# A two-layer graph network on one core: biases and the candidate kept in PSUM, step 2 reordered, and three of four look-ups moved ahead

## The chip, the cores and the metric

One Trainium2 chip, of which the program uses one core. The metric is the device time of one execution in microseconds. Engines are called PE (TensorE), DVE (VectorE), ACT (ScalarE), POOL (GpSimd) and SP (SyncE, which here only issues DMAs).

## The reference

Nodes: 50000 rows of 128 floats. Edges: 25000, sorted by destination. Two graph layers run one after the other, each followed by a layer norm with a residual.

```python
# layer 0
diffs = x[dst] - x[src]
ef = diffs + relu(concat([diffs, e_feat]) @ W_edge + b_edge)
maxes = segment_max(ef, dst, n)               # -inf -> 0
y = x + relu(concat([x, maxes]) @ W_mlp + b_mlp)
x1 = layernorm(x + y)
# layer 1, three steps
h = x1
for _ in range(3):
    t = einsum('nd,kod->kno', h, W_et) + b_et[:, None, :]      # 4 kinds
    a = segment_sum(t[etypes, src], dst, n)
    r, z = sigmoid(ir + hr), sigmoid(iz + hz)
    n = tanh(in_ + r * hn)                    # gi = a @ W_ih.T + b_ih, gh = h @ W_hh.T + b_hh
    h = (1 - z) * n + z * h
gate = sigmoid(concat([h, x1]) @ i_w.T + i_b)
out = layernorm(x1 + gate * (h @ j_w.T + j_b))
```

## The kernel before

A tile is 512 rows (4 chunks of 128). There are 98 node tiles in two streams and 49 edge tiles. The work comes in four stages.

The **first half** treats every node as if it had no incoming edge (so a = 0), runs both layers for it and writes its output row; beside that, one edge tile per round goes through layer 0 (running_max is the segment max as a scan). A round is two node tiles and one edge tile. POOL's `body` gives, in a fixed order: eight indirect gathers of x rows for the edge tile, five `rstd` (each two small tensor ops, a pow and a product, from DVE's moments to the scale and shift that ACT applies), and six places (`place(k, 0)` to `place(k, 5)`). A place is an indirect DMA that serves the second half: first 196 `locate`, which scatter to `where` the row in which the last edge of a destination stands, then `find`, the look-up of an edge's source in `where`, which gives `at_all`. FINDS lists the look-ups done here: all four columns of the first 3 tiles, and 2 of the 4 columns (FOUND_COLUMNS) of the others, 104 in all. The other 92 are done by POOL in step 0.

**Steps 0, 1 and 2** are the three steps of layer 1 for rows that have incoming edges. Each edge tile: four indirect gathers of state rows by `at_all` (POOL), transpose (PE), split in a high and a low part (`high_g` on ACT, `low_g` on DVE), four messages (one per edge type) on PE, `evict` on ACT, which adds the bias of the type, `lay` on DVE, a copy_predicated that picks by type, `running_sum` (the segment sum as a scan), split again (`high_a`, `low_a`), gates. `product3` is three matmuls of the split parts. DVE makes t1, t2, keep, m, next_h; ACT makes the sigmoids and the tanh (`candidate`). Before, evict writes the kinds 1 to 3 into the SBUF tiles `kept`, t2 writes the SBUF tile `n_`, and tanh, m and next_h work on `n_`. Steps 0 and 1 store the new rows and state; step 2 adds the last layer: `final_i`, `final_j` on PE, `gate`, `gated`, `output`, `moments`, `variance`, `rstd` on POOL (one pow), `shift`, `out_rows`, and four indirect scatters of output rows.

The order on each engine is written out by hand in `edge_round` (steps 0 and 1) and `last_round` (step 2). In round k the letters stand for tiles: p = k-1, i = k, n = k+1, a = k+2 (after the change POOL's rounds have also o = k-2). Engines meet only through semaphores, so an engine runs ahead by its own order until a wait holds it. PSUM banks that are not fixed to one use are handed round by the list SPARE: a bank's next use waits until the op named for its last use is done.

## Time and profile before

| | us |
|---|---|
| median of three runs | 3247.1 |
| the three runs | 3199.17, 4304.2, 3247.1 |
| profiled execution, its own time | 3199.92 |
| its span | 3197.8 |
| PE, DVE, ACT, POOL busy | 2930.7, 2733.8, 2323.9, 2322.0 |
| first half, step 0, step 1, step 2 | 1600.8, 459.7, 429.3, 708.0 |

The span runs from the first to the last instruction. Stage ends are where DVE clears the carry of the sum (line 1505). A duration in the profile includes the end of an instruction in which the next one has already started, so the pitch of two starts can be shorter than a duration. In groups and in the timeline the number behind a bar or in brackets is idle time of the engine ahead of the instruction and what ended it; "issue" is idle time for which the profile shows no wait. The mean granted clock of PE was 0.982 of full speed.

### The profile page before, as it was taken

Reading aid. Unit: us, or ns where it says so; the run is one execution under the profiler, and the core shown is the slowest. Engines: PE = TensorE matmul, PEld = TensorE weight load, DVE = VectorE, ACT = ScalarE, POOL = GpSimd, SP = SyncE. Lnnn points to the kernel's source line nnn. Section 1 sums busy time; section 2 is a strip of 40 time slices with the busy share of each in tenths; the row PEclk is TensorE's granted clock in tenths of the full one; section 3 lists DMA queues with packets and bytes.
Section 4 is the critical chain, followed back from the end, with each engine's and each line's share of the span. In section 5 each row is a group of like instructions: output and inputs, shape, how many; then the busy total and the mean of one; then the engine's idle time right before and its main releaser. Section 6 shows DMA issues by size and latency. Waiting matters only on the chain. (4 is left out here: it accounts for less than half of the span.)

```text
span 3197.8 us, 64188 instructions
## 1 busy us (share of the span) xinstructions
PE 2930.7 (92%) x15190; PEld 2190.1 (68%) x15190; DVE 2733.8 (85%) x6069; ACT 2323.9 (73%) x4363; POOL 2322.0 (73%) x2606
## 2 busy tenths in 40 slices
PE   4999999999999999999979999799999688888886
PEld 3777777777777777777657777577777466666664
DVE  5999898989898989989869999699999577777775
ACT  3888888888888888888757777577777355555554
POOL 5777777777777777777677777467664477777775
PEclk9999999999999999999989999899999899999998
DMA  3444454545444344434345555456555344443332
GB/s 70 126 125 124 124 131 115 141 112 135 120 126 129 118 128 124 127 120 135 112 114 155 159 155 156 135 144 170 168 165 158 103 119 118 118 118 109 119 114 73
DMA packets 366639, 408.51 MB, mean 128 GB/s; under 512 B 55067, under 2 KB 237889, under 8 KB 366422
## 3 DMA queue, kind: packets, MB, share of 16 engines
q1 hardware_dynamic: 316374, 332.96, 33.6%
q0 software_dynamic: 50176, 74.63, 11.9%
q14 instruction: 66, 0.54, 0.1%
q8 instruction: 23, 0.38, 0.1%
HBM read 216.99 MB, written 193.15 MB: 128 GB/s over the span
## 5 line engine op out<-in xcount | busy, mean ns | idle before, releaser
L1188 POOL DMA_INDIRECT g<-table,at_all x588 | 723.5, 1230 | 315.8 <-issue 162.0
L125 PE MATMUL bank<-h,wt 128*128 128x512 f32 x882 | 414.0, 596 | 0.0
L1363 DVE COPY_PREDICATED msg<-mask,kept 128x512 f32<-128x512 uint8 x441 | 324.6, 736 | 57.7 <-ACT msg L1258 41.3
L1258 ACT ACTIVATE kept<-bank,bs 128x512 f32<-128x512 f32 x441 | 286.4, 687 | 14.4 <-PE bank L133 10.6
L503 POOL DMA_INDIRECT where<-rows_all,last_all x196 | 213.0, 1087 | 106.5 <-issue 84.7
L703 DVE SCALAR_TENSOR_TENSOR bank<-bank,bs,r 128x512 f32<-128x512 f32 x294 | 219.4, 746 | 81.8 <-ACT r L559 81.8
L1205 POOL DMA_INDIRECT out_rows<-for,last_all x196 | 219.8, 1122 | 77.8 <-issue 62.7
L125 PE MATMUL bank<-x1T,wt 128*128 128x512 f32 x588 | 270.4, 596 | 0.7 <-ACT x1T L554 0.7
L497 POOL DMA_INDIRECT xd<-x_rows,dst_all x196 | 215.0, 1097 | 70.7 <-issue 70.7
L160 PE MATMUL bank<-wt,h 128*128 128x128 f32 x1568 | 254.6, 275 | 0.0
L131 PE MATMUL bank<-g_hi,w_hi 128*128 128x512 f32 x588 | 241.9, 411 | 11.2 <-DVE g_lo L1351 8.8
L160 PEld LDWEIGHTS bank<-wt,h 128*128 128x128 f32 x1568 | 229.5, 192 | 22.9 <-issue 16.1
L564 ACT ACTIVATE z<-bank,brz 128x512 f32<-128x512 f32 x294 | 201.1, 684 | 59.6 <-PE bank L125 51.5
L497 POOL DMA_INDIRECT xs<-x_rows,src_all x196 | 198.6, 1013 | 59.8 <-issue 59.8
L125 PEld LDWEIGHTS bank<-h,wt 128*128 128x128 f32 x882 | 156.3, 191 | 121.6 <-issue 117.2
L132 PE MATMUL bank<-g_lo,w_hi 128*128 128x512 f32 x588 | 235.6, 401 | 0.0
L133 PE MATMUL bank<-g_hi,w_lo 128*128 128x512 f32 x588 | 235.0, 400 | 0.0
L1286 ACT ACTIVATE ez<-bank,brz 128x512 f32<-128x512 f32 x147 | 101.4, 690 | 180.3 <-PE bank L133 178.7
L149 PE MATMUL bank<-ident,g 128*128 128x128 f32 x588 | 95.9, 287 | 146.5 <-DMA g<-table,at_all 146.5
L559 ACT ACTIVATE r<-bank,brz 128x512 f32<-128x512 f32 x294 | 201.9, 687 | 25.8 <-PE bank L125 25.7
L1246 ACT ACTIVATE g_hi<-bank 128x512 fp32r<-128x512 f32 x147 | 88.0, 598 | 181.2 <-PE bank L149 181.2
L569 ACT ACTIVATE bank<-bank,bs 128x512 f32<-128x512 f32 x294 | 193.7, 659 | 26.1 <-DVE bank L703 24.1
(157 smaller groups left out, 9219.5 us busy)
## 6 DMA issues: line engine op xcount, KB each, us to landing
table<-hr SPq DMA_DIRECT2D x196, 256.0 KB, 3.5
h<-state SPq DMA_DIRECT2D x147, 256.0 KB
mask<-mask_d SPq DMA_DIRECT2D x147, 192.0 KB
xr<-x_rows SPq DMA_DIRECT2D x98, 256.0 KB, 3.0
table<-x1r SPq DMA_DIRECT2D x98, 256.0 KB, 4.7
out_rows<-or SPq DMA_DIRECT2D x98, 256.0 KB, 3.0
state<-new_h SPq DMA_DIRECT2D x98, 256.0 KB
table<-hrow SPq DMA_DIRECT2D x98, 256.0 KB
```

The lines of the kernel that those rows point to most:

```text
L125: return nc.tensor.matmul(o, w(name, rows), operand, start=first, stop=last)
L131: nc.tensor.matmul(bank[:, :], w_hi[:, k:k + P], hi[:, :], start=first, stop=False)
L132: nc.tensor.matmul(bank[:, :], w_hi[:, k:k + P], lo[:, :], start=False, stop=False)
L133: return nc.tensor.matmul(bank[:, :], w_lo[:, k:k + P], hi[:, :], start=False, stop=last)
L160: mm = nc.tensor.matmul(bank[:, c * P:(c + 1) * P], operand[:, c * P:(c + 1) * P], w(name), start=False, stop=(c, n) == (CH - 1, len(terms ...
L497: nc.gpsimd.indirect_dma_start(out=to[t.par][:, c, :], out_offset=None, in_=x[:, :], in_offset=bass.IndirectOffsetOnAxis(ap=column(rows_of ...
L503: nc.gpsimd.indirect_dma_start(out=where[:, :], out_offset=bass.IndirectOffsetOnAxis(ap=last_all[:, n:n + 1], axis=0), in_=rows_all[:, n:n ...
L703: nc.vector.scalar_tensor_tensor(gate_bank[u][2][:, :], gate_bank[u][2][:, :], b("hh_n"), r_[u][:, :], ALU.add, ALU.mult).then_inc(t1_read ...
L1188: nc.gpsimd.indirect_dma_start(out=g[u][:, c, :], out_offset=None, in_=tables[s][:, :], in_offset=bass.IndirectOffsetOnAxis(ap=column(at_a ...
L1205: nc.gpsimd.indirect_dma_start(out=out[:, :], in_=or_[t.par][:, c, :], in_offset=None, out_offset=bass.IndirectOffsetOnAxis(ap=column(last ...
L1258: nc.scalar.activation(to[:, :], spare(f"t{kind}", t)[:, :], ACT.Identity, bias=b(f"et{kind}")).then_inc(e_ready, 1)
L1363: nc.vector.copy_predicated(msg[t.par][:, :], mask[t.par][:, kind - 1, :], kept[kind - 1][:, :]).then_inc(laid, 1)
```

## The change

- The first half makes three of four look-ups of a tile: FOUND_COLUMNS is 3, and a seventh place ends POOL's round. Step 0 makes one look-up per tile.
- `evict` of kinds 1 to 3 adds the bias in the message's own PSUM bank, and `lay` reads it there; `kept` and `n_` are gone. t2, tanh and m work in the bank of the candidate's product, and next_h reads it. The banks are therefore released later: t1 to t3 by `laid`, the candidate's by h_ready.
- Steps 0 and 1: PE and ACT take kind 0 ahead of kind 1; SP stores rows ahead of its loads; POOL's gathers and look-up have another order; DVE's t1 moves over the seam of the round.
- Step 2 has a new order on every engine: final_i and final_j for tile p early in the round, the DVE chain as shown, POOL with four gathers, three scatters of a tile one older than before, rstd, and the last scatter.

```diff
-        FOUND_COLUMNS = 2
+        FOUND_COLUMNS = 3
...
-                    PLACES = 6
+                    PLACES = 7
...
                         place(k, 5)
+                        place(k, 6)
...
-                for k in range(-2, ET + 1):
-                    body(*stages(0, k))
-            MESSAGE_OF_STEP = [[1, 0, 2, 3], [1, 0, 2, 3]]
-            EVICT_OF_STEP = [[1, 0, 2, 3], [1, 0, 2, 3]]
+                for k in range(-2, ET + 2):
+                    i = Tile(0, k)
+                    body(*[t if t.exists() else None for t in (i + (-2), i + (-1), i, i + 1, i + 2)])
+            MESSAGE_OF_STEP = [[0, 1, 2, 3], [1, 0, 2, 3]]
+            EVICT_OF_STEP = [[0, 1, 2, 3], [1, 0, 2, 3]]
...
                         ("g", 1, (g_lo_ready, 1, n0, 0)),
-                        ("t1", 1, (e_ready, KT, n0, 0)),
-                        ("t0", 1, (e_ready, KT, n0, 1)),
-                        ("t2", 1, (e_ready, KT, n0, 2)),
-                        ("t3", 1, (e_ready, KT, n0, 3)),
+                        ("t0", 1, (e_ready, KT, n0, 0)),
+                        ("t1", 1, (laid, 3, n0, 0)),
+                        ("t2", 1, (laid, 3, n0, 1)),
+                        ("t3", 1, (laid, 3, n0, 2)),
...
                         ("hn", 0, (t1_ready, 1, n0, 0)),
-                        ("in", 0, (t2_ready, 1, n0, 0)),
+                        ("i", -1, (gate_ready, 1, 0, 0)),
+                        ("j", -1, (yo_ready, 1, 0, 0)),
+                        ("t1", 1, (laid, 3, n0, 0)),
                         ("t0", 1, (e_ready, KT, n0, 1)),
+                        ("in", 0, (h_ready, 1, n0, 0)),
+                        ("t2", 1, (laid, 3, n0, 1)),
+                        ("t3", 1, (laid, 3, n0, 2)),
...
                         def edge_round(p, i, n, a):              # SP
+                            store_rows(p)
                             load_aux(a)
                             load_h(a)
                             store_state(i)
-                            store_rows(p)
                         def last_round(p, i, n, a):
-                            load_x1(i)
-                            load_h(a)
-                            load_aux(a)
+                            load_aux(n)
+                            load_h(i)
+                            load_x1(p)
...
-                        def edge_round(p, i, n, a):              # POOL
+                        def edge_round(o, p, i, n, a):
+                            find(a, 3)
                             gather(n, 3, first=False)
-                            find(a, 2)
+                            gather(n, 0, first=False)
+                            gather(n, 2, first=False)
+                            gather(a, 1, first=True)
+                        def last_round(o, p, i, n, a):
                             gather(a, 2, first=True)
-                            find(a, 3)
                             gather(a, 0, first=False)
                             gather(a, 1, first=False)
-                        def last_round(p, i, n, a):
-                            gather(a, 3, first=True)
+                            gather(a, 3, first=False)
+                            scatter(o, 2, first=True)
+                            scatter(o, 0, first=False)
+                            scatter(o, 3, first=False)
                             rstd(p)
-                            gather(a, 0, first=False)
-                            gather(a, 2, first=False)
-                            gather(a, 1, first=False)
-                            scatter(p, 1, first=True)
-                            scatter(p, 0, first=False)
-                            scatter(p, 3, first=False)
-                            scatter(p, 2, first=False)
+                            scatter(o, 1, first=False)
...
                                 else:                            # ACT, evict
-                                    freed(act, laid, 3 * (n0 + t.n - 1) + kind)
-                                    to = kept[kind - 1]
+                                    to = bank
...
                             gate(p)                              # ACT, last_round
                             high_g(n)
                             reset_gate(i)
-                            update_gate(i)
                             evict(n, 1)
                             evict(n, 0)
+                            update_gate(i)
+                            evict(n, 2)
                             candidate(i)
-                            evict(n, 2)
                             evict(n, 3)
                             out_rows(p)
                             high_a(n)
...
-                                nc.vector.tensor_tensor(n_[t.par][:, :], in_bank(t)[:, :], t1_[t.par][:, :], ALU.add).then_inc(t2_ready, 1)
+                                bank = in_bank(t)
+                                nc.vector.tensor_tensor(bank[:, :], bank[:, :], t1_[t.par][:, :], ALU.add).then_inc(t2_ready, 1)
...
+                        def last_round(p, i, n, a):              # DVE, the new order
+                            gated(p)
+                            low_g(n)
+                            output(p)
                             t1(i)
-                        def last_round(p, i, n, a):
-                            next_h(p)
-                            lay(i, 3)
-                            running_sum(i)
-                            low_a(i)
-                            gated(p)
-                            output(p)
-                            low_g(n)
                             moments(p)
-                            t1(i)
+                            t2(i)
                             variance(p)
-                            t2(i)
+                            lay(n, 1)
                             keep(i)
-                            lay(n, 1)
+                            lay(n, 2)
+                            m(i)
+                            lay(n, 3)
+                            next_h(i)
                             shift(p)
-                            m(i)
-                            lay(n, 2)
+                            running_sum(n)
+                            low_a(n)
...
                         def last_round(p, i, n, a):              # PE
                             transpose_g(n)
+                            update_of_h(i)
                             candidate_of_h(i)
+                            final_i(p)
+                            final_j(p)
                             reset_of_a(i)
-                            candidate_of_a(i)
                             update_of_a(i)
                             message(n, 1)
                             message(n, 0)
+                            candidate_of_a(i)
                             message(n, 2)
                             message(n, 3)
                             reset_of_h(n)
-                            update_of_h(n)
-                            final_i(i)
-                            final_j(i)
```

## Rows read from the trace of the kernel before

**Rows 1.** Busy time of each engine by stage, in us with counts.
```profile
0.00:1600.80 1600.80, 1549.38 (x8673) 1138.87 (x8673) 1415.94 (x3764) 1315.28 (x2599) 1207.83 (x1681) 1.00 0.44 122
1600.80:2060.50 459.70, 406.12 (x1862) 316.86 (x1862) 407.27 (x590) 315.46 (x539) 341.61 (x288) 0.97 0.53 147
2060.50:2489.80 429.30, 404.93 (x1862) 313.96 (x1862) 395.82 (x590) 312.15 (x539) 268.86 (x196) 0.97 0.56 157
2489.80:3197.80 708.00, 570.27 (x2793) 420.42 (x2793) 514.76 (x1128) 381.03 (x686) 503.69 (x441) 0.96 0.38 110
```

**Rows 2.** First and last start of one DVE op per tile: first half, steps 0, 1, 2.
```profile
L801 DVE SCALAR_TENSOR_TENSOR ey<-bank,xd x49: 682/684/692, 72.1 to 1581.0; 128x512 f32<-128x512 f32 x49
...
L1351 DVE TENSOR_TENSOR g_lo<-bank,g_hi x49: 672/692/694, 1611.8 to 2037.2; 128x512 fp32r<-128x512 f32 x49
...
L1351 DVE TENSOR_TENSOR g_lo<-bank,g_hi x49: 664/676/692, 2071.7 to 2466.5; 128x512 fp32r<-128x512 f32 x49
...
L1351 DVE TENSOR_TENSOR g_lo<-bank,g_hi x49: 680/692/693, 2503.5 to 3155.4; 128x512 fp32r<-128x512 f32 x49
```

**Rows 3.** Groups of POOL, 300 to 1500 us (busy, mean ns; idle before).
```profile
L503 POOL DMA_INDIRECT where<-rows_all,last_all x138 | 150.6, 1091 | 61.0 <-issue 61.0
...
L482 POOL TENSOR_SCALAR ve_x<-mv_x 128x4 f32<-128x4 f32 x76 | 29.6, 390 | 27.7 <-DVE mv_x L695 27.0
...
L483 POOL TENSOR_SCALAR nm_x<-mv_x 128x4 f32<-128x4 f32 x76 | 17.3, 228 | 6.0
```

**Rows 4.** Timeline of POOL, one place behind another (start, us).
```profile
735.75 0.97 POOL L503 DMA_INDIRECT where<-rows_all,last_all  x1 [0.30 <-issue]
```

**Rows 5.** Groups of POOL in step 0, 1650 to 2000 us.
```profile
L1188 POOL DMA_INDIRECT g<-table,at_all x158 | 181.0, 1146 | 48.1 <-issue 42.0 <-DMA at_all<-where,src_all 6.1
L1196 POOL DMA_INDIRECT at_all<-where,src_all x79 | 98.9, 1252 | 24.1 <-issue 23.5 <-DMA at_all<-where,src_all 0.6
```

**Rows 6.** Waits in step 0 (1650 to 2000) and step 1 (2090 to 2440).
```profile
PE bank L149 <- DMA g<-table,at_all: 28.8, 37, 5.6
...
POOL g L1188 <- PE bank L149: 65.6, 33, 2.5
```

**Rows 7.** Groups of POOL in step 2, 2600 to 3100 us.
```profile
L1188 POOL DMA_INDIRECT g<-table,at_all x147 | 175.3, 1193 | 40.7 <-issue 40.4 <-ACT for L1313 0.3
L1205 POOL DMA_INDIRECT out_rows<-for,last_all x148 | 167.9, 1135 | 52.4 <-issue 49.6 <-ACT for L1313 2.8
L1214 POOL TENSOR_TENSOR frs<-fve,minus_half 128x4 f32<-128x4 f32 x36 | 38.8, 1077 | 25.4 <-DVE fve L1464 25.1
```

**Rows 8.** Gathers and scatters of the whole run: shortest, median, longest ns.
```profile
L1188 POOL DMA_INDIRECT g<-table,at_all x588: 996/1112/3377, 1601.9 to 3148.3; - x196
...
L1205 POOL DMA_INDIRECT out_rows<-for,last_all x196: 978/987/1807, 2534.1 to 3188.6; - x196
```

**Rows 9.** Groups of DVE: m in the first half (300 to 1300) and in step 1 (2090 to 2440).
```profile
L717 DVE SCALAR_TENSOR_TENSOR bank<-z,bank 128x512 f32<-128x512 f32 x191 | 131.5, 688 | 0.0
...
L1414 DVE SCALAR_TENSOR_TENSOR en<-ez,en 128x512 f32<-128x512 f32 x43 | 29.2, 680 | 0.0
```

**Rows 10.** Timeline of step 2: final products, norm, DVE's chain.
```profile
2807.76 0.39 PE L139 MATMUL bank<-brows,ones 128*128 128x512 bf16 x1 [0.58 <-DVE new_h L1428]
...
2811.22 0.69 DVE L1435 TENSOR_TENSOR bank<-bank,fgate 128x512 f32<-128x512 f32 x1
...
2814.39 0.86 DVE L1451 BATCH_NORM_STATS2 fst<-fyo 128x6 f32<-128x128 f32 x4
...
2815.73 0.72 DVE L1393 SCALAR_TENSOR_TENSOR et<-bank,bs,er 128x512 f32<-128x512 f32 x1
...
2819.03 0.68 DVE L1414 SCALAR_TENSOR_TENSOR en<-ez,en 128x512 f32<-128x512 f32 x1
2819.63 0.72 DVE L1363 COPY_PREDICATED msg<-mask,kept 128x512 f32<-128x512 uint8 x1
```

**Rows 11.** Landings of the transfers of the state tables (h is loaded from them).
```profile
DMA to landing us min/median/max: 2.0/3.5/7.6
```

More of the change, by code:

```diff
@@ L1001, in build @@
             g_hi, g_lo, a_hi, a_lo, h_hi, h_lo = (two(n, cols, F32R) for n in ("g_hi", "g_lo", "a_hi", "a_lo", "eh_hi", "eh_lo"))
-            msg, a, r_, z_, t1_, n_, new_h = (two(n, cols) for n in ("msg", "a", "er_", "ez_", "et1_", "en_", "new_h"))
-            kept = [sbo(f"kept{k}", cols) for k in range(1, KT)]
+            msg, a, r_, z_, t1_, new_h = (two(n, cols) for n in ("msg", "a", "er_", "ez_", "et1_", "new_h"))
             zh_ = sbo("ezh_", cols)
@@ L1250, in evict @@
                                 act.wait_ge(t_full, KT * (n0 + t.n) + message_place[kind] + 1)
+                                bank = spare(f"t{kind}", t)
                                 if kind == 0:
@@ L1255, in evict @@
                                 else:
-                                    freed(act, laid, 3 * (n0 + t.n - 1) + kind)
-                                    to = kept[kind - 1]
-                                nc.scalar.activation(to[:, :], spare(f"t{kind}", t)[:, :], ACT.Identity,
-                                                     bias=b(f"et{kind}")).then_inc(e_ready, 1)
+                                    to = bank
+                                nc.scalar.activation(to[:, :], bank[:, :], ACT.Identity, bias=b(f"et{kind}")).then_inc(e_ready, 1)
                         def high_a(t):
@@ L1290, in candidate @@
                                 act.wait_ge(t2_ready, n0 + t.n + 1)
-                                nc.scalar.activation(n_[t.par][:, :], n_[t.par][:, :], ACT.Tanh, bias=b("ih_n")).then_inc(n_ready, 1)
+                                bank = in_bank(t)
+                                nc.scalar.activation(bank[:, :], bank[:, :], ACT.Tanh, bias=b("ih_n")).then_inc(n_ready, 1)
                         def h_rows(t):
@@ L1322, in edge_round @@
                             high_a(i)
+                            evict(n, 0)
                             evict(n, 1)
-                            evict(n, 0)
                             evict(n, 2)
@@ L1363, in lay @@
                                 nc.vector.copy_predicated(msg[t.par][:, :], mask[t.par][:, kind - 1, :],
-                                                          kept[kind - 1][:, :]).then_inc(laid, 1)
+                                                          spare(f"t{kind}", t)[:, :]).then_inc(laid, 1)
                         def running_sum(t):
@@ L1399, in t2 @@
                                 v.wait_ge(t1_ready, n0 + t.n + 1)
-                                freed(v, h_ready, n0 + t.n - 1)
-                                nc.vector.tensor_tensor(n_[t.par][:, :], in_bank(t)[:, :], t1_[t.par][:, :], ALU.add).then_inc(t2_ready, 1)
+                                bank = in_bank(t)
+                                nc.vector.tensor_tensor(bank[:, :], bank[:, :], t1_[t.par][:, :], ALU.add).then_inc(t2_ready, 1)
                         def keep(t):
@@ L1413, in m @@
                                 v.wait_ge(z_ready, n0 + t.n + 1)
-                                nc.vector.scalar_tensor_tensor(n_[t.par][:, :], z_[t.par][:, :], 1.0, n_[t.par][:, :],
+                                bank = in_bank(t)
+                                nc.vector.scalar_tensor_tensor(bank[:, :], z_[t.par][:, :], 1.0, bank[:, :],
                                                                ALU.subtract, ALU.mult).then_inc(m_ready, 1)
@@ L1473, in edge_round @@
                         def edge_round(p, i, n, a):
+                            t1(p)
                             lay(i, 3)
@@ L1579, in candidate_of_a @@
                                     bank = in_bank(t)
-                                    freed(pe, t2_ready, n0 + t.n)
+                                    freed(pe, h_ready, n0 + t.n)
                                 product3(bank, "ih_n", a_hi[t.par], a_lo[t.par], True, True).then_inc(in_full, 1)
@@ L1605, in edge_round @@
                             update_of_a(p)
+                            message(n, 0)
                             message(n, 1)
-                            message(n, 0)
                             message(n, 2)
```

7 lines of the change are left out of this document (1 added, 6 removed).

## The prediction

> **What bounds the kernel now.** I read the page's slices first and then asked for busy time by stage [rows 1]: four stages, the first half and steps 0, 1 and 2, take 1600.8, 459.7, 429.3 and 708.0 us. They have four different limits, so a mean over the span says nothing about this change.
>
> In the first half PE is busy 1549 of 1601 us, and I put the rest to its ends; a round (pitch of the 49 edge tiles) is (1581.0-72.1)/48 = 31.4 us [rows 1, 2]. PE is the bound. But POOL is close behind it. Its ops are short and each indirect DMA carries 0.3 us of issue, so its busy share of 75% misleads. Add idle that is issue and what is left of waiting is small: POOL waits for DVE's moments (ve_x) 27.7 us in the 1200 us of 300 to 1500, which is 38.1 rounds, so 0.7 us per round, and perhaps 0.15 more in rare long gaps that go by the name of issue [rows 3]. POOL's slack is 0.7 to 0.85 us of 31.4.
>
> In steps 0 and 1 the same rounds of 12 DVE ops and 30 matmuls run; only step 0 has look-ups. Their pitches are (2037.2-1611.8)/48 = 8.86 and (2466.5-2071.7)/48 = 8.22 us [rows 2]. In step 0 POOL makes 4 gathers at 1.146+0.30 and 2 look-ups at 1.252+0.31, 8.9 us [rows 5]: POOL is the bound, and PE waits 28.8 us for gathers [rows 6]. In step 1 POOL waits for PE instead (65.6 us [rows 6]); PE is busy 405 and DVE 396 of 429 us with the ends [rows 1]: they share the bound.
>
> In step 2 the pitch is (3155.4-2503.5)/48 = 13.58 us [rows 2]. POOL's 8 indirect DMAs and one pow come to 4x1.193 + 4x1.135 + 1.08, plus 2.44 of issue (40.4/147 and 49.6/148 us, four of each), 12.83 us; it also waits 25.1/36.8 = 0.68 us for the variance, and 0.08 for ScalarE. That is 13.59, the whole pitch [rows 7]. PE is busy 570 of 708 us there [rows 1]. POOL with its wait is the bound, and the wait comes from where rstd(p) stands: behind only one gather of its round.
>
> **The change part by part.** The sum is made against the profiled run, 3199.9 us (span 3197.8 and 2.1 around it). The lowest of the three timed runs, 3199.2, agrees; their median, 3247.1, is 1.5% above.
>
> (1) One more place per first-half round on POOL. Locates end after 28 rounds instead of 33, and 46 look-ups more come in, so 47 rounds carry 7 places where they had 6. The seventh stands behind the sixth with no tensor op between, so it costs 0.97+0.30 = 1.27 us [rows 4], up to the mean 1.091+0.30 = 1.39 [rows 3]. Slack of 0.7 to 0.85 covers part; 0.42 to 0.69 us per round is left, with POOL now the bound at about 32.0 us. What is late next is the scale and shift for ScalarE's row outputs, and through them PE's transposes. 47 x 0.56 = 26 us longer. Bounds: if POOL's tensor ops, of which ve_x now takes 0.390 us where nm_x with the same shape takes 0.228, are stretched less in the new phase, about nothing; if none of the wait can be used, 47 x 1.39 = 65 us. I take +26, as the wait is the last thing ahead of those very ops and a late POOL uses it up first.
>
> (2) Step 0 with one look-up per tile. POOL: 4x1.446 + 1.56 = 7.34 us, under 8.22. The work and the order of DVE and PE are those of step 1, so step 0 takes step 1's pitch: 48 x 0.64 = 31 us, which is also the difference of the two stages, 30.4 us. Some of the long POOL DMAs at step 0's start (the longest gather took 3.377 us [rows 8]) may stay, so I take -27; bounds -31 and -20. The new order of gathers (find, three gathers of n, one of a) changes labels only: for each tile there is still one wait on the transpose of the tile two back, ahead of its first gather, then three more.
>
> (3) Biases and candidate in their banks. ScalarE writes PSUM in place of kept; DVE lays from PSUM; t2 and tanh work in the bank, m and next_h read it. m from a bank took 688 ns in the first half, m in SBUF 680 ns in step 1 [rows 9]. For copy_predicated from PSUM and t2 into PSUM there is no row; nearest are these two, so 8 ns either way, at most 6 ops x 8 ns x 98 rounds = 5 us either way. I take 0, as m's next op starts 0.60 us after it in the timeline [rows 10], which leaves the last 80 ns of a duration beside other work. ScalarE is busy 312 of 429 us in step 1, so anything there is hidden. New waits: PE's transposes of the next tile need lay(n,1) and message 1 needs lay(n-1,3). The first ends one op after next_h, about when PE ends the transpose of h, which it does first; it hides there and would cost 0.1 us per round (10 us) if the lays were later. PE's candidate waits for the h of the tile before, for which PE has already waited in the round before to transpose it: nothing. DVE's edge order is the old one, t1 only moved over the round's seam.
>
> (4) SP in steps 0 and 1 stores rows ahead of the loads. Aux loads now queue behind ScalarE's row copy, under 1 us later, and their user is lay(n,1) most of a round on: nothing.
>
> (5) Step 2's orders. On POOL, four gathers and three scatters now stand ahead of rstd(p), and the scatters belong to a tile whose rows were ready a round ago. Neither wait of 0.68 nor 0.08 should remain: 12.83. Below that, the fastest gather is 0.996 and the fastest scatter 0.978 us [rows 8]: 4x0.996+4x0.978+1.08+2.44 = 11.4. Which one is open, as durations vary with what DVE does.
>
> What is late next I worked out as a loop, as DVE's order and PE's are both new. DVE from gated(p) to next_h(i): gated, low_g, output, t1, t2, three lays, keep, m at 0.60 to 0.63 apart, moments 1.34 (2815.73-2814.39), variance about 0.2, next_h's 0.7: 8.3 to 8.4 us [rows 10]. Then PE: final_i and final_j of that tile, from the start of the first bias to gated on DVE 2811.22-2807.76 = 3.46 us [rows 10]. Together 11.85. PE's other work fits behind: products of h for the next tile and its transposes are now ahead of final_i and fill DVE's 8.4 us. shift, running_sum, high_a and low_a follow next_h and end about when final_j does. PE alone needs at most 570/49 = 11.6 us per tile [rows 1]. So the new pitch lies between 11.85 and 12.83. I take 12.2, nearer the lower end: the scatters' median of 0.987 and the gathers' of 1.112 over the run lie nearer their fastest than their means in step 2 do [rows 7, 8]. 48 x 1.38 = -66 us; bounds -36 and -83. Fill (13.7 us) and drain (42.4 us) keep their length: the last tile still goes through finals, norm and four scatters.
>
> Here the Trainium skill (SBUF — State Buffer, Who interferes with whom) speaks to that choice: a VectorE instruction with two SBUF inputs contends with a GpSimd instruction that reads SBUF, one with a PSUM input doesn't. Five of eight such DVE ops per tile lose their second SBUF input, and by that rule POOL would come near 11.4, and the loop of 11.85 would decide.
>
> Sum: 3199.9 + 26 - 27 + 0 - 66 = 3133 us, 2.1% under the run before.
>
> **Rivals.**
> A: the seventh place is absorbed in the first half, because POOL's stretched ops get shorter in the new phase. For it: ve_x's 0.390 us against nm_x's 0.228 [rows 3]. Against: the working above leaves 0.42 us over at the least. 3199.9-27-66 = 3107.
> B: POOL's DMAs in step 2 fall to their fastest and the DVE-PE loop decides at 11.85: -83 in place of -66, 3116. For it: the scatters' median is 987 ns [rows 8]. Against: in no stretch shown do they fall so far; the gathers' means are 1.146 in step 0 and 1.193 in step 2 [rows 5, 7].
> C: only the wait goes, at 12.83: -36, 3163. For it: the number of DMAs is the same.
> D, the slower side: h arrives late in step 2. load_h(i) now stands behind load_aux(n), which waits for the running sum two tiles ahead of n; laid out with the steps of [rows 10], that sum ends 10 us after gated, SP's three issues follow, and h leaves 5.4 us before reset_of_h needs it. The old order waits for keep alone. Landings of state loads took 2.0 to 7.6 us, median 3.5 [rows 11]. PE has about 0.1 us free there, so a landing of L costs L-5.4 per round. At 7.6 the pitch is 14.05, +23 where I forecast -66: 3199.9+26-27+23 = 3222. It decides from a landing of 7.2 us on (pitch 13.6).
> That the change does not do what it says: that look-ups would not move. The counts rule it out: 46 of step 0's 92 look-ups go.
>
> **How the numbers follow.** Forecast 0.45, A 0.15, B 0.15, C 0.15, D 0.10. The likeliest's own range is 3110 to 3160. Leaving out D and the outer halves of the rest, 8 in 10 lie in 3097 to 3185. 2%, about what a measurement of this kernel can tell, is 64 us, so 3136: A, B and half the forecast lie under it, 0.52; above 3264 almost nothing, some cases of D with a long first half, 0.04; the rest, 0.44, is within 2%.
>
> **What would show it.** First half: pitch of edge tiles 32.0 us, ve_x's wait gone, PE under 99% busy; if the pitch stays 31.4, (1) is wrong. Step 0: pitch 8.2, POOL waiting on PE. Step 1: 8.2 as now; more would be the PSUM operands or lay(n,1) ahead of the transposes. Step 2: pitch 12.2, no wait at frs, mean gather and scatter near 1.1 us. If the pitch stays above 13 with POOL idle, look at what PE waits for ahead of reset_of_h (D) or final_i (the loop). The prediction fails most easily by the first half, where 0.6 us of 31 decides 26 us.

## The result and the profile after

The changed kernel took 3110.86 us (median of 4 runs, 3108.64 to 3113.84), the kernel before 3227.76 us (median of 4, lowest 3199.17); the comparison leaves disturbed runs of before out, and its ratio is 0.9667, 95% interval 0.9572 to 0.9762: faster. The profiled execution took 3113.84 us, with a span of 3111.7. The forecast was 3133 us in a range of 3097 to 3185. Rival B had 3116 us, with a loop of 11.85 us deciding step 2; that loop is one of two limits found there.

Busy time by stage, after (columns as in [rows 1]):

```profile
0.00:1630.20 1630.20, 1558.57 (x8527) 1134.28 (x8673) 1422.11 (x3763) 1309.42 (x2599) 1262.69 (x1727) 1.00 0.42 120
1630.20:2059.80 429.60, 405.77 (x1862) 315.76 (x1862) 394.68 (x589) 308.07 (x539) 249.58 (x242) 0.97 0.55 157
2059.80:2489.70 429.90, 404.68 (x1862) 314.43 (x1862) 394.75 (x590) 308.04 (x539) 203.02 (x196) 0.97 0.55 157
2489.70:3111.70 622.00, 557.74 (x2744) 407.89 (x2793) 494.68 (x1128) 377.20 (x686) 470.64 (x441) 0.97 0.42 125
```

Against [rows 1] the stages moved by +29.4, -30.1, +0.6 and -86.0 us, -86.1 in all. So the moved look-ups and the faster step 0 cancel, and the gain is step 2. The first and last start of one DVE op per tile, as in [rows 2]:

```profile
L802 DVE SCALAR_TENSOR_TENSOR ey<-bank,xd x49: 681/687/692, 75.2 to 1610.4; 128x512 f32<-128x512 f32 x49
...
L1351 DVE TENSOR_TENSOR g_lo<-bank,g_hi x49: 670/677/693, 1641.6 to 2035.7; 128x512 fp32r<-128x512 f32 x49
...
L1351 DVE TENSOR_TENSOR g_lo<-bank,g_hi x49: 669/677/692, 2071.9 to 2466.7; 128x512 fp32r<-128x512 f32 x49
...
L1351 DVE TENSOR_TENSOR g_lo<-bank,g_hi x49: 680/681/692, 2499.9 to 3068.8; 128x512 fp32r<-128x512 f32 x49
```

The mean pitches are 31.98, 8.21, 8.22 and 11.85 us. What answers to [rows 3] in the first half (POOL's groups, then one wait of ScalarE, 300 to 1500 us):

```profile
L503 POOL DMA_INDIRECT where<-rows_all,last_all x129 | 135.6, 1051 | 43.7 <-issue 43.7
...
L482 POOL TENSOR_SCALAR ve_x<-mv_x 128x4 f32<-128x4 f32 x74 | 29.4, 397 | 5.9 <-issue 0.2
...
ACT x1r L588 <- POOL shift_x L487: 80.2, 38, 4.1
```

The wait for DVE's moments ahead of ve_x (27 us before) is gone. Now ScalarE's row output waits for POOL, 2.1 us each time: POOL is the bound there. The groups of POOL in step 0, and in step 2 those that answer to [rows 5] and [rows 7]:

```profile
L1189 POOL DMA_INDIRECT g<-table,at_all x161 | 167.3, 1039 | 109.9 <-issue 109.9
L1197 POOL DMA_INDIRECT at_all<-where,src_all x40 | 40.2, 1005 | 12.2 <-issue 12.2
...
L1189 POOL DMA_INDIRECT g<-table,at_all x162 | 178.8, 1103 | 49.4 <-issue 49.4
L1206 POOL DMA_INDIRECT out_rows<-for,last_all x162 | 165.0, 1018 | 45.1 <-issue 45.1
L1215 POOL TENSOR_TENSOR frs<-fve,minus_half 128x4 f32<-128x4 f32 x40 | 42.3, 1058 | 0.4
```

In step 0 a gather fell from 1.146 to 1.039 us and a look-up from 1.252 to 1.005, and the idle time ahead of a gather is 0.68 us where 0.30 is the usual issue: POOL has time left. In step 2 a gather fell from 1.193 to 1.103, a scatter from 1.135 to 1.018, and frs waits for nothing: 4 x 1.103 + 4 x 1.018 + 1.06 + 2.33 of issue (94.5 us over the 40.5 tiles of the stretch) = 11.87 us, the whole pitch. POOL is full there. One turn of the other loop, in the timeline of step 2:

```profile
2803.07 0.38 PE L160 MATMUL bank<-wt,new_h 128*128 128x128 f32 x2 [0.49 <-DVE new_h L1429]
...
2806.24 0.70 DVE L1436 TENSOR_TENSOR bank<-bank,fgate 128x512 f32<-128x512 f32 x1 [0.53 <-PE bank L160]
...
2813.78 0.68 DVE L1429 TENSOR_TENSOR new_h<-ezh_,bank 128x512 f32<-128x512 f32 x1
...
2814.91 0.38 PE L160 MATMUL bank<-wt,new_h 128*128 128x128 f32 x2 [0.48 <-DVE new_h L1429]
```

PE waits for new_h, starts the last products, and DVE's gated waits for PE: 3.17 us, then 7.54 from gated to next_h, then 1.13 to PE's next start, 11.84 in all. Two limits meet at the same pitch, and only experiments tell them apart. Of the 86.0 us that step 2 lost, 48 x 1.73 = 83 are the pitch; the first tile also comes 3.5 us sooner (10.2 us into the step against 13.7), and the end is 0.5 us longer.

### The profile page after: what moved, and what is told of

The parts are those of the page before. It is cut to its first block and busy times, and to the rows that moved or that the text cites. A ratio compares the mean times of both kernels' runs of the same rounds, so it can differ in the third digit from the quotient of the medians.

```text
span 3111.7 us, 63660 instructions
## 1 busy us (share of the span) xinstructions
PE 2926.8 (94%) x14995; PEld 2172.4 (70%) x15190; DVE 2706.2 (87%) x6069; ACT 2302.7 (74%) x4363; POOL 2185.9 (70%) x2606
## 5 line engine op out<-in xcount | busy, mean ns | idle before, releaser
L1189 POOL DMA_INDIRECT g<-table,at_all x588 | 625.0, 1063 | 458.6 <-issue 235.9
L1363 DVE COPY_PREDICATED msg<-mask,bank 128x512 f32<-128x512 uint8 x441 | 323.2, 733 | 32.1 <-ACT bank L1258 12.5
L1258 ACT ACTIVATE bank<-bank,bs 128x512 f32<-128x512 f32 x441 | 276.0, 666 | 60.6 <-PE bank L133 57.1
L125 PE MATMUL bank<-x1T,wt 128*128 128x512 f32 x588 | 280.1, 606 | 0.7 <-ACT x1T L555 0.7
L131 PE MATMUL bank<-g_hi,w_hi 128*128 128x512 f32 x588 | 250.5, 426 | 17.5 <-DVE g_lo L1351 8.5
L497 POOL DMA_INDIRECT xd<-x_rows,dst_all x196 | 206.6, 1054 | 76.3 <-issue 76.3
L1206 POOL DMA_INDIRECT out_rows<-for,last_all x196 | 199.9, 1020 | 62.6 <-issue 53.4
L588 ACT ACTIVATE x1r<-y,shift_x,rs_x 128x128 f32<-128x128 f32 x392 | 160.9, 482 | 108.1 <-POOL shift_x L487 108.1
L570 ACT ACTIVATE bank<-bank,bs 128x512 f32<-128x512 f32 x294 | 192.9, 656 | 25.9 <-DVE bank L704 23.8
L718 DVE SCALAR_TENSOR_TENSOR bank<-z,bank 128x512 f32<-128x512 f32 x294 | 202.3, 688 | 0.3
```

The costliest lines, as they stand in the source:

```text
L125: return nc.tensor.matmul(o, w(name, rows), operand, start=first, stop=last)
L131: nc.tensor.matmul(bank[:, :], w_hi[:, k:k + P], hi[:, :], start=first, stop=False)
L497: nc.gpsimd.indirect_dma_start(out=to[t.par][:, c, :], out_offset=None, in_=x[:, :], in_offset=bass.IndirectOffsetOnAxis(ap=column(rows_of ...
L1189: nc.gpsimd.indirect_dma_start(out=g[u][:, c, :], out_offset=None, in_=tables[s][:, :], in_offset=bass.IndirectOffsetOnAxis(ap=column(at_a ...
L1206: nc.gpsimd.indirect_dma_start(out=out[:, :], in_=or_[t.par][:, c, :], in_offset=None, out_offset=bass.IndirectOffsetOnAxis(ap=column(last ...
L1258: nc.scalar.activation(to[:, :], bank[:, :], ACT.Identity, bias=b(f"et{kind}")).then_inc(e_ready, 1)
```

## The experiments

All stage lengths are in the order first half, step 0, step 1, step 2, read from the same marks as before. For step 0 and the first half the question was what each part gave; for step 2 which limit held.

**e1: only the look-ups.** The kernel before, with

```diff
-        FOUND_COLUMNS = 2
+        FOUND_COLUMNS = 3
...
-                    PLACES = 6
+                    PLACES = 7
...
+                        place(k, 6)
...
-                            find(a, 2)
```

> The kernel before with the look-ups alone moved (three columns in the first half, a seventh place, one look-up per tile in step 0). Theory (POOL's slack is used up): first half longer by the 29 us seen in the changed kernel, from 1600.8 to 1630, step 0 shorter by 30 to 430, step 2 unchanged at 13.6 us per tile; total 3198 to 3202, no gain. Rival (the gain of the first part comes from PSUM operands): step 0 stays near 8.8 us per tile and the total rises by 25 us or more.

Measured: 3226.03 us (10 runs), ratio 1.0047 (1.0007 to 1.0087). Stages 1628.2, 463.9, 429.8, 700.7. The first half gets longer by 27 us as expected, but step 0 gains nothing with one look-up less per tile: its theory missed there, and the rival's step 0 came. Step 2, whose code is that of before, took 700.7 us here and 708.0 in the kernel before, so single traces of the same code lie 7 us apart:
```profile
2521.90:3222.60 700.70, 554.82 (x2744) 417.61 (x2793) 514.26 (x1128) 380.76 (x686) 503.44 (x441) 0.97 0.39 111
```

POOL in step 0 (1678 to 2008 us):

```profile
L1189 POOL DMA_INDIRECT g<-table,at_all x147 | 214.5, 1459 | 46.3 <-issue 44.1 <-DMA at_all<-where,src_all 2.1
L1197 POOL DMA_INDIRECT at_all<-where,src_all x37 | 60.6, 1638 | 11.3 <-issue 11.3
```

Five DMAs take 4 x 1.459 + 1.638 = 7.5 us where six had taken 7.1: a DMA has no fixed price. The timeline shows why:

```profile
1852.56 0.69 DVE L1414 SCALAR_TENSOR_TENSOR en<-ez,en 128x512 f32<-128x512 f32 x1
1852.58 3.37 POOL L1189 DMA_INDIRECT g<-table,at_all  x1 [0.30 <-issue]
1853.16 0.69 DVE L1379 TENSOR_TENSOR a_lo<-a,a_hi 128x512 fp32r<-128x512 f32 x1
1853.76 0.69 DVE L1428 TENSOR_TENSOR new_h<-ezh_,en 128x512 f32<-128x512 f32 x1
1854.37 0.75 DVE L1363 COPY_PREDICATED msg<-mask,kept 128x512 f32<-128x512 uint8 x1
1855.27 0.75 DVE L1363 COPY_PREDICATED msg<-mask,kept 128x512 f32<-128x512 uint8 x1 [0.15 <-DVE msg L1363]
1855.90 0.74 DVE L1393 SCALAR_TENSOR_TENSOR et<-bank,bs,er 128x512 f32<-128x512 f32 x1
1856.25 1.00 POOL L1197 DMA_INDIRECT at_all<-where,src_all  x1 [0.30 <-issue]
```

The gather begins 0.02 us after m and ends at 1855.95, just as t1 starts: m and the four DVE instructions behind it read two SBUF operands each, and t1 is the first that reads a bank. 25 of the 184 DMAs of that stretch took 3.4 us. Counted over step 0 without its ends, the length of a DMA follows the number of such DVE instructions beside it: none or one, 98 DMAs, all 0.99 to 1.05 us; three, 52 DMAs, 1.52 on average; six (these five and the end of the one before), 26 DMAs, all 3.36 to 3.38. The Trainium skill (SBUF — State Buffer, Who interferes with whom) states that a DVE instruction with two SBUF inputs contends with a GpSimd instruction that reads SBUF; this trace agrees, with 3.37 us against the 1.00 of an undisturbed DMA.

**e2: the look-ups back.** The kernel after, with the reverse of that diff (PLACES 6, FOUND_COLUMNS 2, find(a, 2) and find(a, 3) in step 0).

> The changed kernel with the look-ups put back (two columns in the first half, six places, two look-ups per tile in step 0), all else as changed. Theory: the first half returns to 1601 us. In step 0 gathers now take 1.04 and look-ups 1.0 us, so POOL needs 4 x 1.34 + 2 x 1.30 = 7.96 us per tile, under DVE's 8.17; step 0 stays at 430 and the total is 3085, 29 us under the changed kernel. Rival (POOL needs 8.9 us there whatever DVE's operands are): step 0 goes back to 8.8 us per tile and 460 us, total 3114, as the changed one.

Measured: 3084.45 us (4 runs), ratio 0.9567 (0.948 to 0.9654). Stages 1602.1, 431.1, 429.9, 622.1; the rows of steps 0 and 2, and the scatters:

```profile
1602.10:2033.20 431.10, 405.96 (x1862) 315.78 (x1862) 394.59 (x590) 307.93 (x539) 301.53 (x288) 0.97 0.57 157
...
2463.10:3085.20 622.10, 557.57 (x2744) 408.44 (x2793) 492.35 (x1128) 376.90 (x686) 467.68 (x441) 0.97 0.44 125
...
L1205 POOL DMA_INDIRECT out_rows<-for,last_all x163 | 165.0, 1012 | 45.8 <-issue 45.8
```

The first half is back, and step 0 stays at 431 us with all 92 look-ups. So within the changed kernel the moved look-ups cost 28 us and give 1.5; it is faster without them.

**e3: only the banks.** The kernel before, with kinds 1 to 3, t2, tanh, m and next_h in the banks, their releases by `laid` and h_ready, and kind 0 ahead of kind 1; orders of DVE, POOL, SP and all of step 2 as before.

```diff
-                                    to = kept[kind - 1]
+                                    to = bank
...
-                                                          kept[kind - 1][:, :]).then_inc(laid, 1)
+                                                          spare(f"t{kind}", t)[:, :]).then_inc(laid, 1)
```

> The kernel before with biases and the candidate chain in PSUM banks (and kind 0 ahead of kind 1 in steps 0 and 1, which the banks ask for); orders, queues and look-ups as before. Theory (DVE ops with fewer SBUF inputs leave POOL's DMAs alone): mean gather 1.04 us in step 0 and 1, step 0's pitch 8.2 to 8.3 us with all 92 look-ups in it (430 us), step 2's POOL work down to about 11.9 us per tile, but its pitch held by the old order between 12.3 and 13; total 3110 to 3145. Rival (the shorter DMAs come from the new orders): gathers stay at 1.15 us and more, pitches 8.8 and 13.5, total 3200.

Measured: 3162.17 us (4 runs), ratio 0.9816 (0.9727 to 0.9905). Stage rows of steps 0 and 2, and POOL in step 2 (2536 to 3016 us):

```profile
1602.10:2029.34 427.24, 405.25 (x1862) 315.73 (x1862) 393.45 (x590) 307.54 (x539) 303.56 (x288) 0.97 0.57 158
...
2456.30:3157.50 701.20, 556.26 (x2744) 418.67 (x2793) 512.13 (x1128) 377.31 (x686) 483.02 (x441) 0.96 0.38 111
```

```profile
L1205 POOL DMA_INDIRECT out_rows<-for,last_all x141 | 167.4, 1187 | 61.7 <-issue 46.5 <-ACT for L1313 14.9 <-PE bank L149 0.3
L1188 POOL DMA_INDIRECT g<-table,at_all x143 | 147.4, 1031 | 39.6 <-issue 39.3 <-ACT for L1313 0.3
L1214 POOL TENSOR_TENSOR frs<-fve,minus_half 128x4 f32<-128x4 f32 x36 | 38.7, 1076 | 25.6 <-DVE fve L1465 25.2
```

Step 0 falls by 32 us, with six DMAs per tile. Step 2, 701.2 us at a pitch of 13.44, misses the 12.3 to 13 that I had expected. It is 7 us under the kernel before but level with e1, which had the operands in SBUF, so no gain of the banks alone is shown there. Gathers fell from 1.193 to 1.031 us, but scatters grew from 1.135 to 1.187, so POOL's work fell by 0.4 us per tile and not by the 0.9 expected, and what it saved turns up as waits: 14.9 us for ScalarE's rows (2.8 before), with frs's 25 us unchanged. I read that as the chain of one tile deciding under the old order; no run tests it.

**e5, e6: the operands back in SBUF.** e2 with kept and n_ again, orders and bank releases as after; e6 the same with kept alone.

```diff
-                                    to = bank
+                                    freed(act, laid, 3 * (n0 + t.n - 1) + kind)
+                                    to = kept[kind - 1]
...
-                                bank = in_bank(t)
-                                nc.vector.tensor_tensor(bank[:, :], bank[:, :], t1_[t.par][:, :], ALU.add).then_inc(t2_ready, 1)
+                                freed(v, h_ready, n0 + t.n - 1)
+                                nc.vector.tensor_tensor(n_[t.par][:, :], in_bank(t)[:, :], t1_[t.par][:, :], ALU.add).then_inc(t2_ready, 1)
```

> The kernel after with two look-ups per tile back in step 0 and with the operands back in SBUF: evict of kinds 1 to 3 writes kept, t2, tanh and m use n_, next_h reads n_. Orders, bank rotation and release points stay those of after, so only the place of the operands differs from the kernel with the look-ups back (its stages: 1602.1, 431.1, 429.9, 622.1, span 3085.2). Theory 'place' (POOL's DMAs get longer when DVE works with two SBUF operands): step 0 goes back to about 460 us with gathers near 1.15 to 1.4 us, and step 2, where POOL has no wait left at 11.84 us, to POOL's old work of 12.83 us per tile: 622 + 48 x 0.99 = about 670 us, with a mean gather near 1.19 and a scatter near 1.13; span about 3160. Rival 'release' (the gain of step 0 and step 2 comes from the new release points and orders): step 0 stays at 431, step 2 at 622, span 3085, gathers near 1.04 in step 0.

> As the kernel of the run with all operands in SBUF, but only kept is back in SBUF: evict of kinds 1 to 3 writes it and the three copy_predicated of a tile read it; t2, tanh, m and next_h stay in the bank. If each DVE instruction with two SBUF operands costs POOL about the same, three of the five that had moved to PSUM are back and some 60% of the difference returns: step 0 near 448, step 2 near 650. If only the copy_predicated matters, it is as with all operands in SBUF; if only m and next_h matter, it is as with the look-ups back (431 and 622). With the theory 'release' nothing changes: 431 and 622.

Measured: e5 3153.41 us, ratio 0.9782 (0.9698 to 0.9865), stages 1602.3, 459.6, 432.2, 660.0; e6 3096.73 us, ratio 0.9602 (0.9521 to 0.9683), stages 1602.7, 429.4, 432.9, 633.6. Stage rows of e5's steps 0 and 2, and its DMAs in step 2:

```profile
1602.30:2061.89 459.59, 407.12 (x1862) 317.55 (x1862) 407.57 (x589) 315.15 (x539) 339.56 (x288) 0.97 0.52 147
...
2494.10:3154.10 660.00, 577.28 (x2793) 416.65 (x2793) 499.09 (x1128) 377.80 (x686) 508.12 (x441) 0.96 0.40 118
```

```profile
L1206 POOL DMA_INDIRECT out_rows<-for,last_all x151 | 185.0, 1225 | 42.4 <-issue 42.4
L1189 POOL DMA_INDIRECT g<-table,at_all x151 | 163.2, 1081 | 46.0 <-issue 46.0
```

Only the place of the operands differs between e5 and e2 (and two waits that a reused SBUF tile needs; e6 has the one on `laid` and keeps its step 0), and it is worth 28.5 us in step 0, 2.3 in step 1 and 37.9 in step 2. ScalarE's writes move with DVE's reads; that the reads are what counts rests on the overlaps counted in e1. The theory "place" holds, and "release" falls; in step 2 the scatters grew (1.225 us against 1.012 in e2), while the gathers stayed (1.081 against 1.078), where I had expected both to grow. e6 fits none of its cases in both steps: with kept in SBUF step 1's gathers are stretched as much as in e5 (1.330 and 1.332 us against 1.034 after), yet step 0 costs nothing and step 2 11.5 of the 37.9 us. So it is not the number of such instructions per tile that sets the cost; I take it to be which DMA meets which of them.

**e10, e12: the look-ups with operands in SBUF.** e10 is the kernel after with kept and n_ as in e5. e12 is e1 with POOL's order in steps 0 and 1 that of after.

> The kernel after (one look-up per tile in step 0) with the operands back in SBUF (kept and n_), orders and release points as after. Prediction's step (2): with five DMAs per tile POOL is under the others whatever the operands, 4 x 1.50 + 1.43 = 7.4 us from the run with SBUF operands and six DMAs, so step 0 takes step 1's pitch and 432 us. Rival: with operands in SBUF fewer DMAs do not help, because POOL then meets DVE's instructions at a worse point and DMAs of 3.4 us appear, as in the run that had only the look-ups moved: step 0 near 460 us, with a tenth of the DMAs at 3.4 us. First half 1630, step 1 432, step 2 660 in either case.

> The kernel before, with three of four look-ups in the first half as in the run that had only that, and POOL's order in steps 0 and 1 that of after (look-up, three gathers of n, first gather of a). Operands stay in SBUF, and PE, ScalarE, DVE, SP keep the orders of before. Theory 'order of POOL': the DMAs of 3.4 us (25 of 184 in step 0 there, 2 of 197 with all of after's orders and SBUF operands) came from the point of DVE's round at which POOL stands; with this order they are gone and step 0 takes 432 us. Rival: DVE's t1 over the seam, kind 0 ahead of kind 1 or SP's order made the difference, and step 0 stays at 464 us with a tenth of its DMAs at 3.4 us. First half 1629, step 1 430, step 2 701 to 708 in either case.

One execution each. e10 took 3153.17 us, stages 1629.3, 431.9, 431.0, 658.9; e12 took 3222.45 us, stages 1630.2, 456.7, 429.6, 703.9. Step 0 of e10, then of e12:

```profile
1629.30:2061.20 431.90, 406.90 (x1862) 314.53 (x1862) 397.09 (x589) 311.56 (x539) 305.45 (x242) 0.97 0.55 157
```

```profile
1630.20:2086.88 456.68, 413.12 (x1862) 322.66 (x1862) 397.43 (x590) 311.96 (x539) 336.21 (x242) 0.95 0.53 148
```

With all of after's orders one look-up per tile is enough (e10, 2 of 197 DMAs at 3.4 us); with POOL's order alone it isn't (e12, 15 of 190). POOL's order alone was not the cause; kind 0 ahead of kind 1, SP's order and the releases of the banks are left (DVE's sequence in these steps is the same in both), and which of them shifts POOL against DVE was not separated. Against the kernel after, e10 also gives what the banks are worth where one look-up is left: 2.3 us in step 0, 1.1 in step 1 and 36.9 in step 2.

**e7: rstd early.** e2 with rstd(p) behind the first gather of its round again.

```diff
                             gather(a, 2, first=True)
+                            rstd(p)
...
-                            rstd(p)
                             scatter(o, 1, first=False)
```

> The kernel with the look-ups back, and on POOL in step 2 rstd(p) stands behind the first gather of its round again, as in the kernel before; the scatters stay those of tile o. Prediction's step (5): the wait of 0.68 us came from that place, so it comes back, and as POOL has no slack the pitch grows from 11.84 to about 12.5: 622 + 32 = 654 us. Rival: it came from the chain rstd, shift, out_rows, scatter inside one round; with the scatters one tile older POOL only runs later by a few us with respect to DVE, no wait comes back, and step 2 stays at 622 within 2 us.

Measured: 3536.74 us (4 runs), ratio 1.097 (1.0876 to 1.1064); step 2 takes 1076.3 us, the other stages stay. Both expectations were far off. One turn of it in the timeline:

```profile
2821.95 1.04 POOL L1214 TENSOR_TENSOR frs<-fve,minus_half 128x4 f32<-128x4 f32 x1 [11.28 <-DVE fve L1465]
...
2825.87 1.70 POOL L1188 DMA_INDIRECT g<-table,at_all  x1 [0.30 <-issue]
...
2831.14 1.12 PE L149 MATMUL bank<-ident,g 128*128 128x128 f32 x4 [7.83 <-DMA g<-table,at_all]
...
2838.52 0.70 DVE L1436 TENSOR_TENSOR bank<-bank,fgate 128x512 f32<-128x512 f32 x1 [9.92 <-PE bank L160]
...
2842.95 0.16 DVE L1465 TENSOR_SCALAR fve<-fmv 128x4 f32<-128x4 f32 x1
2843.20 1.04 POOL L1214 TENSOR_TENSOR frs<-fve,minus_half 128x4 f32<-128x4 f32 x1 [9.08 <-DVE fve L1465]
```

rstd now stands ahead of gathers whose transposes stand ahead of final_i on PE; final_i leads to gated, moments and variance, and variance to the next rstd. That closes a ring with no slack: 21.25 us per tile. A part of it is PE's clock: the mean granted clock of step 2 is 0.81 against 0.97 in e2, and behind PE's wait of 7.83 us the four transposes and the four products of h take 1.12 and 3.26 us, against 0.65 and 1.88 in e2, 1.9 us per tile. In the kernel before final_i ended PE's round, and POOL's wait behind the same place was only 0.68 us. So the new PE order needs the new POOL order.

**e4, e8, e9: the two limits of step 2.** e4 is the kernel after with three scatters per tile (the output rows of the second chunk of each tile are left out); e8 is e2 with low_g out of the loop; e9 has both.

```diff
                             rstd(p)                     # POOL, e4 and e9
-                            scatter(o, 1, first=False)
...
-                            gate(p)                     # ACT, e8 and e9
                             high_g(n)
+                            gate(p)
...
-                            gated(p)                    # DVE, e8 and e9
                             low_g(n)
+                            gated(p)
```

> The changed kernel with three scatters per tile in step 2 in place of four; the fourth chunk's output rows are left out. POOL's work falls by 1.3 us to 10.5 per tile. Theory (the loop from gated through next_h and the final products decides): pitch stays at 11.84 us, and POOL waits 1.3 us per tile for the variance. Rival (POOL decides, as it never waits in the changed kernel): pitch falls to PE's 11.6 or below, step 2 by 10 us or more.

> The kernel with the look-ups back, and in step 2 DVE takes low_g(n) ahead of gated(p) and ScalarE high_g(n) ahead of gate(p). That takes low_g's 0.6 us out of the loop gated .. next_h, final products. Theory 'loop alone' decides at 11.84: the pitch falls to PE's 11.4 us, step 2 to 622 - 21 = about 601, span 3064. Rival 'POOL as well': POOL had no wait left either (4 x 1.104 + 4 x 1.018 + 1.058 + 2.33 of issue = 11.87 us), so the pitch stays at 11.84 and step 2 at 621 to 622, span 3084, with DVE's wait for PE at gated gone or moved.

> As the kernel with low_g ahead (step 2 at a pitch of 11.71 us, 615.5 us long), but step 2 makes three scatters per tile (the output rows of the second chunk of each tile are left out), so POOL's work falls to about 10.5 us. With both limits down PE's busy time of 11.35 to 11.4 us per tile is next: pitch 11.4, step 2 about 594 us, against 613.6 at a pitch of 11.80 with three scatters and low_g where it was. If the pitch stays at 11.7, POOL was not what stopped the kernel with low_g ahead; if it stays at 11.8, low_g was not part of the loop.

| step 2 | four scatters | three scatters |
|---|---|---|
| low_g in the loop | 622.1 us, pitch 11.84 (e2) | 613.6 us, pitch 11.80 (e4) |
| low_g ahead | 615.5 us, pitch 11.71 (e8) | 600.0 us, pitch 11.50 (e9) |

frs in e4, in e8 and in e9:

```profile
L1215 POOL TENSOR_TENSOR frs<-fve,minus_half 128x4 f32<-128x4 f32 x41 | 42.7, 1041 | 38.7 <-DVE fve L1464 38.7
```

```profile
L1188 POOL DMA_INDIRECT g<-table,at_all x164 | 176.0, 1073 | 50.0 <-issue 50.0
L1205 POOL DMA_INDIRECT out_rows<-for,last_all x164 | 166.7, 1017 | 45.4 <-issue 45.4
L1214 POOL TENSOR_TENSOR frs<-fve,minus_half 128x4 f32<-128x4 f32 x41 | 43.4, 1059 | 0.4
```

```profile
L1214 POOL TENSOR_TENSOR frs<-fve,minus_half 128x4 f32<-128x4 f32 x42 | 43.5, 1036 | 28.0 <-DVE fve L1464 27.9
```

In e4 a whole scatter less leaves the pitch at 11.80, and POOL now waits for the variance, 0.94 us per tile: the loop holds it. In e8 the loop is shorter by 0.6 us and the pitch falls by 0.13 only, with POOL without a wait: POOL holds it. In e9 both are away and the pitch falls to 11.50. The expected 11.4 and 594 us were 0.1 and 6 us too low; PE's own 555 us of work, 11.33 per tile, is near, but no run shows that it is what holds e9. So the two limits lie within 0.15 us of each other, and either edit alone gives a quarter of a per cent. e8 is the fastest complete kernel of the study: 3076.7 us (3075.98 to 3077.96), ratio 0.9546 (0.9466 to 0.9627), 34 us under the kernel after.

**e11: sixteen rounds with seven places.** In the kernel after the edge tiles kept a pitch of 31.47 us for 13 rounds and only then went to 32.0. e11 is e2 with

```diff
-        FOUND_BEFORE = 3
+        FOUND_BEFORE = 10
...
+                    MORE = 16
...
+                        if k + 2 < MORE:
+                            place(k, 6)
```

> The kernel with the look-ups back, but the first 16 of the first half's 52 rounds have a seventh place and the others six; the tiles 3 to 9 get all four look-ups there, 14 DMAs more in the first half. Theory 'lead': in the kernel after, the pitch of the edge tiles stayed 31.47 us for 14 rounds before it went to 32.0, because POOL started with a lead over the other engines and used it up first. Then these places cost nothing: first half 1602 us within 2, mean pitch 31.4. Rival 'each place costs its 0.54 us': first half 1602 + 16 x 0.54 = 1611 us. Step 0 is within 2 us of 431 in either case.

One execution: 3087.26 us, stages 1604.7, 428.9, 429.6, 621.8. The stage row:

```profile
0.00:1604.70 1604.70, 1551.54 (x8673) 1139.16 (x8673) 1415.89 (x3764) 1314.65 (x2599) 1224.92 (x1695) 1.00 0.43 122
```

14 more DMAs cost 2.6 us, not 9. The first 13 pitches stay at 31.47 us, the next two are 31.98, and then it is 31.47 again: that is the lead being used up, and it accounts for 1.0 us. The other 1.6 us come behind the last edge tile. As step 0 gains nothing from fewer look-ups once the banks are in (428.9 us here, 431.1 in e2), it brings nothing.

## Why the prediction was right, and where its steps were not

The profiled total came out 19 us under the forecast, inside the range. The errors of the steps did not all add up: step 0 came out right with a reason that does not hold by itself. By steps:

**(1) The seventh place: right in mechanism, its size in part luck.** +26 forecast, +29.4 measured, and e1 gives +27. Pitch 32.0 as worked out, the ve_x wait gone, PE busy 1559 of 1630 us. But only 35 of the 48 pitches are longer, as POOL first uses up its lead, which takes 7 us off the forecast. Five of them are 0.7 to 1.9 us longer still (6 us together; their cause stays open), the last is 2.1 us longer than it was, and the first edge tile comes 3.1 us later (75.2 against 72.1).

**(2) Step 0: right in size (-27 against -30.1), wrong in its pricing.** The step "4 x 1.446 + 1.56 = 7.34 us, under 8.22" took a DMA's duration as a price that stays when others go. In e1 the five that were left grew to 7.5 us plus issue, and step 0 took 463.9 us. In the changed kernel the banks suffice (e2: 431.1 with two look-ups), and with the other orders the look-ups suffice without the banks (e10: 431.9). So the moved look-ups were neither needed nor enough by themselves. That the size came out was luck: I had put the banks, which hold step 0 at 431 us, at nothing.

**(3) The banks: wrong.** I took 0 and looked only at the durations of the moved instructions. Those did stay: t2 691 to 700 ns, m 691 to 701, next_h 676 to 685, lay 728 to 736 ns. What changed was POOL: e5 against e2 puts 68.7 us on where the operands lie, and with the moved look-ups in place (e10 against the kernel after) it is still 40.3. I had weighed such a fall of POOL's durations in (5) and in rival B for step 2 alone; it held in step 0 too. lay(n,1) ahead of the transposes hid as said: PE waited 0.8 us for it and the weight loads 1.3, in all of step 1.

**(4) SP's order: no effect seen.** Step 1 went from 429.3 to 429.9 us. It wasn't run alone.

**(5) Step 2: the mechanism right, the term mis-sized, -66 against -86.0.** The pitch is 11.85, not 12.2. The lower bound, the loop of 11.85, is a real limit (e4), though that it fits to 0.01 us is luck: gated to the end of next_h took 8.2 us where I had 8.3 to 8.4, and PE's part 3.6 where I had 3.46. What I sized wrong was POOL, which I left at a mean between its old durations and its fastest. It settled at 11.87; with the same orders and SBUF operands the pitch is 12.63 (e5). Its gathers, 1.103 us, did not fall to the fastest, 0.996. The claim that 0.68 us of wait came from rstd's place was too small a view of it: e7 shows that the place is worth 454 us under the new orders. The parts of step 2, from 708.0 us: the banks without the order give 7 (e3), which e1 has without any edit to step 2; the order without the banks gives 48 (e5), near the 36 of rival C; both give 86.

**The rivals.** A: no, POOL decides the first half. B: its time, 3116, is 2 us off the profiled execution, and its loop is a limit; but the DMAs did not fall to their fastest, and the loop does not decide alone, as POOL is full at the same pitch (e8). C: its pitch of 12.83 is approached only with the operands in SBUF, 12.63 in e5 and 12.60 in e10. D: no wait for h is among the twelve longest of step 2.

## What to carry to other kernels

Where GpSimd issues indirect DMAs beside VectorE, count VectorE's instructions with two SBUF operands that run back to back, and put one operand of each in PSUM where a bank is free: that gave 69 us of 3153 here (e5 to e2), and 40 with the look-ups moved, with no instruction less. Don't price a GpSimd DMA by its mean and subtract; with fewer of them the rest can grow, as from 7.1 us for six to 7.5 for five. Before an op on one engine's queue is moved ahead of others, follow the ring that it closes through all engines' orders, since with one PE order the wait at that place was 0.68 us per tile, and with another the place cost 9.4, some 1.9 of it by PE's lower clock.

## What the hardware showed that was not expected

- An indirect DMA of GpSimd gets longer beside VectorE instructions with two SBUF operands. In step 0 of e1, without its ends, it took 0.99 to 1.05 us beside none or one, 1.52 on average beside three, and 3.37 beside six in a row, and these last ended within 0.06 us of the start of the first VectorE instruction that read PSUM. That instruction is not always the end of it: in step 2 of e5 four scatters beside six such instructions took 4.13 to 4.17 us. One can be enough, too: in step 1 of e5 some DMAs beside a single one took 1.48 us.
- Two engines can lock on to each other. The long DMAs of e1 at 1836.19, 1844.38, 1852.58 and 1860.76 us each start together with m. One of them and the three behind it, 3.37 + 1.00 + 1.00 + 1.60 us and 4 x 0.30 of issue, fill 8.2 us, just the pitch of VectorE's rounds, so the next m meets a DMA again. POOL gets through four DMAs a round that way where five are needed, until VectorE has to wait: the next m comes 12.4 us later. With the same look-ups, e10 has 2 of 197 such DMAs and e1 25 of 184, and their steps 0 are 32 us apart.
- copy_predicated from PSUM took 728 to 736 ns, from SBUF 731 to 738 in the kernel before: the operand's place costs VectorE itself nothing.
